# Run-out of an attention loop on one Trainium2 core: last pair scaled by tile on two engines, turned into other PSUM banks, last group's products in a bank of their own

**Profile.** How to read it: one execution, slowest core, us unless ns; L and a number is a source line. 1 busy time by engine, 2 the same in 40 slices (tenths; PEclk the granted TensorE clock), 3 DMA queues, 4 the chain that set the end, 5 groups by cost and what they waited for, 6 DMA issues and landing times. The chain is left out here.

```text
span 253.3 us, 6877 instructions
## 1 busy us (share of the span) xinstructions
PE 216.9 (86%) x2468; PEld 189.6 (75%) x2468; DVE 185.6 (73%) x352; ACT 194.2 (77%) x800; POOL 109.2 (43%) x110
## 2 busy tenths in 40 slices
PE   6989984789999999999999999999689666596930
PEld 6979724787988988888898888888579554596730
DVE  6756865456879779787977878778479689689490
ACT  0765874799998999899899989989547846697660
POOL 2100010167566585756658575644201172072460
PEclk9988999799999999999999999999999999755895
DMA  8500036655464545546454552600000000000038
GB/s 131 83 13 17 10 120 212 245 191 194 150 228 166 207 148 192 189 158 232 166 201 144 192 187 104 223 4 3 3 0 3 0 3 3 1 0 0 4 62 124
DMA packets 42993, 27.30 MB, mean 108 GB/s; under 512 B 24977, under 2 KB 42943, under 8 KB 42959
## 3 DMA queue, kind: packets, MB, share of 16 engines
q1 hardware_dynamic: 37046, 26.07, 31.9%
q10 hardware_dynamic: 5784, 0.71, 1.9%
q0 software_dynamic: 128, 0.08, 0.2%
HBM read 1.36 MB, written 1.18 MB: 10 GB/s over the span
## 5 line engine op out<-in xcount | busy, mean ns | idle before, releaser
L763 ACT ACTIVATE maps<-psum,neg_max 128x96 f32<-128x96 f32 x288 | 94.8, 356 | 10.5 <-PE psum L1403 6.9
L571 POOL TENSOR_TENSOR maps<-maps,rden 128x768 f32<-128x768 f32 x36 | 53.0, 1472 | 43.6 <-DVE rden L1102 43.6
L763 ACT ACTIVATION_READ_ACCUMULATOR maps<-psum,neg_max 128x1 f32 x288 | 63.7, 221 | 0.0
L1092 DVE TENSOR_REDUCE neg_max<-psum 128x8 f32<-128x768 f32 x36 | 34.5, 958 | 28.4 <-PE psum L1377 28.4
L1114 DVE COPY turned<-psum 96x1024 f32<-96x1024 f32 x36 | 43.6, 1212 | 5.2 <-PE psum L1403 3.8
L1403 PE MATMUL psum<-ident,maps 128*96 128x128 f32 x288 | 37.5, 273 | 1.6 <-DVE turned L1114 0.8
L1403 PEld LDWEIGHTS psum<-ident,maps 128*96 128x96 f32 x288 | 31.6, 126 | 3.1 <-DVE turned L1114 1.1
L1370 PE MATMUL psum<-u_st,x_stack 128*128 128x384 f32 x72 | 25.7, 357 | 2.2 <-DMA u_st<-u_split 2.2
L1375 PE MATMUL psum<-bias_hi,token_ident 96*128 96x384 f32 x72 | 24.9, 346 | 0.0
L1372 PE MATMUL psum<-u_st,x_stack 128*96 128x384 f32 x72 | 24.9, 345 | 0.0
L1377 PE MATMUL psum<-bias_lo,token_ident 100*128 100x384 f32 x72 | 24.8, 344 | 0.0
(11 more groups left out here) (199 smaller groups left out, 437.3 us busy)
## 6 DMA issues: line engine op xcount, KB each, us to landing
u_st<-u_split SPq DMA_DIRECT2D x96, 192.0 KB
x_stack<-shared SPq DMA_DIRECT2D x40, 96.0 KB, 2.0
maps<-in_x SPq DMA_DIRECT2D x8, 144.0 KB, 3.5
x_stack<-shared SPq DMA_DIRECT2D x4, 144.0 KB, 2.1
out_y<-maps SPq DMA_DIRECT2D x6, 96.0 KB, 3.1
out_y<-maps ACTq DMA_DIRECT2D x6, 96.0 KB, 3.5
bias_lo<-gate_sb SPq DMA_DIRECT2D x24, 18.0 KB
x_stack<-shared SPq DMA_DIRECT2D x4, 48.0 KB, 1.9
```

The source lines that it names most:

```text
L571: pool.tensor_tensor(at, at, rden[:, rows, :].unsqueeze(3).to_broadcast([P, 2, H, N]), ALU.mult).then_inc(probs_ready, 1)
L763: e = act.activation(probs[:, t // 2 % SLOTS, t % 2, h], bank_s[t % 4][:, h * N:(h + 1) * N], ACT.Exp, bias=neg_max[:, t % BODY, h:h + 1], ...
L1092: dve.tensor_reduce(neg_max[:, rows_of(k), :], scores.rearrange("p r (h k) -> p r h k", h=H), AX.X, ALU.max, negate=True).then_inc(max_rea ...
```

**Starting point.**

- median of 3 runs: 256.99 us (256.97 to 257.11)
- the profiled execution: 255.07 us
- its span: 253.3 us
- mean granted clock of TensorE: 0.939 of 2.4 GHz
- busy in the span: TensorE 216.9 us (86%), ScalarE 194.2 (77%), VectorE 185.6 (73%), GpSimd 109.2 (43%)
- chain that ended last, read back to: 182.67 us

**Task.**

```python
# layer 0: attention along rows, 4 heads of 32
xn = layernorm(groupnorm(x))
scores = einsum('bihqk', q, k) + tri_bias + mask_bias        # 96 rows x 4 heads x 96 x 96
a = softmax(scores, axis=-1)
o = einsum('bihqk,bikhd->biqhd', a, v) * sigmoid(xn @ wg + bg)
x = x + o @ wo + bo
# layer 1: triangle product
zn = layernorm(groupnorm(x))                                 # needs sums over all of x
x = x + gate * (layernorm(einsum('bikh,bjkh->bijh', a1, b1)) @ z_w + z_b)
```

**Patch.** Six things are edited:

1. The last pair (35) is scaled by tile: VectorE inverts the sums of tile 70 in step 35, behind those of pair 34, and GpSimd scales that tile alone (128 x 384). VectorE inverts those of tile 71 behind the copy of pair 33, waits for its own inverse, and scales that tile itself; both stand in step 35 ahead of o 21 and y 20.
2. The last pair is turned into banks 4 and 5 (`turning_bank`), so its transposes don't wait for the copy of pair 34. It waits for all exponentials, for GpSimd's tile and for VectorE's.
3. Group 23's products (values and output weights) go to bank 3 (`out_bank`). Values of pair 35 no longer wait for y 21, the output products of group 23 not for y 22, and o 23 not for the output products of group 22.
4. The gate product of group 23 moves from step 37 to step 36, ahead of the last pair's transposes, with a wait for o 21.
5. The residual's transposes move: quad 0 behind the last pair's transposes (step 37), quad 1 to the end of step 37, quad 2 to the end of step 38, and quads 3, 4 and 5 behind the mean (`RES_EARLY` = 3). ScalarE copies quads 0 and 1 behind the table load, and quad 2 between the two last squares.
6. The 6 unread products ahead of y 23 are gone.

```diff
@@ -282,6 +282,7 @@
...
     probs_ready = sem("probs_ready")
+    last_scaled = sem("last_scaled")
     v_done = sem("v_done")
...
@@ -340,6 +341,8 @@
...
+        if k >= PAIRS:
+            return BLOCKS - 1 if k == PAIRS else None
         g = group_at(k, 1, -1)
...
@@ -392,12 +395,19 @@
...
-    RES_EARLY = 4
-    RES_BANKS = 4
+    RES_EARLY = 3
...
-        return 4 + q % RES_BANKS
+        return (6, 7, 4, 5, 7, 4)[q]
+
+    def turning_bank(j):
+
+        return 4 if j == PAIRS - 1 else 2
+
+    def out_bank(g):
+
+        return banks[3] if g == BLOCKS - 1 else bank_o
...
@@ -565,10 +575,11 @@
...
             if live(k - 1):
-                at = probs[:, (k - 1) % SLOTS]
-                rows = slice(2 * (k - 1) % BODY, 2 * (k - 1) % BODY + 2)
+                tiles = 1 if k == PAIRS else 2
+                at = probs[:, (k - 1) % SLOTS, 0:tiles]
+                rows = slice(2 * (k - 1) % BODY, 2 * (k - 1) % BODY + tiles)
                 pool.wait_ge(rden_ready, k)
-                pool.tensor_tensor(at, at, rden[:, rows, :].unsqueeze(3).to_broadcast([P, 2, H, N]),
+                pool.tensor_tensor(at, at, rden[:, rows, :].unsqueeze(3).to_broadcast([P, tiles, H, N]),
                                    ALU.mult).then_inc(probs_ready, 1)
...
@@ -793,9 +804,6 @@
...
                 value_copy(value_group(k))
-            for q in (2 * (k - PAIRS), 2 * (k - PAIRS) + 1):
-                if 0 <= q < RES_EARLY:
-                    res_copy(q)
             if k % (2 * SPAN) == 2 * SPAN - 1 and SQUARE_LAG <= k < PAIRS:
...
@@ -819,7 +827,10 @@
...
         load_table(2, ACT.Sqrt)
+        res_copy(0)
+        res_copy(1)
         square_outputs(QUADS - 1, slice(BLOCKS - 4, BLOCKS - 1))
+        res_copy(2)
         square_outputs(QUADS, slice(BLOCKS - 1, BLOCKS))
...
@@ -1096,10 +1107,14 @@
...
                 minus_max(k + 1)
-            if live(k - 1):
+            if 0 < k < PAIRS:
...
                 dve.reciprocal(rden[:, rows_of(k - 1), :], den[:, rows_of(k - 1), :]).then_inc(rden_ready, 1)
+            last = rows_of(PAIRS - 1)
+            if k == PAIRS - 1:
+                dve.wait_ge(exp_done, TILES - 1)
+                dve.reciprocal(rden[:, last.start, :], den[:, last.start, :]).then_inc(rden_ready, 1)
             g = u_group(k)
...
@@ -1111,21 +1126,30 @@
...
                 need(dve, pv_done, j - 1)
+                first = turning_bank(j) * BANK
                 dve.tensor_copy(turned[0:N, :, 2 * (j % SPAN):2 * (j % SPAN) + 2].rearrange("p h n t -> p n h t"),
-                                psum[0:N, 2 * BANK:4 * BANK].rearrange("p (n h t) -> p n h t", n=2, h=H)).then_inc(t_ready, 1)
+                                psum[0:N, first:first + 2 * BANK].rearrange("p (n h t) -> p n h t", n=2, h=H)).then_inc(t_ready, 1)
+            if k == PAIRS - 1:
+                dve.wait_ge(exp_done, TILES)
+                dve.reciprocal(rden[:, last.stop - 1, :], den[:, last.stop - 1, :]).then_inc(rden_ready, 1)
+                at = probs[:, (PAIRS - 1) % SLOTS, 1]
+                dve.wait_ge(rden_ready, PAIRS + 1)
+                dve.tensor_tensor(at, at, rden[:, last.stop - 1, :].unsqueeze(2).to_broadcast([P, H, N]),
+                                  ALU.mult).then_inc(last_scaled, 1)
             y, g = y_group(k), o_group(k)
-            if y is not None:
+            if y is not None and g != BLOCKS - 1:
                 dve.wait_ge(y_done, y + 1)
...
                 dve.scalar_tensor_tensor(o_sb[:, g % 2].rearrange("p i q -> p (i q)"),
-                                         g_sb[:, g % 2].rearrange("p i q -> p (i q)"), 1.0, bank_o[:, 0:GN],
+                                         g_sb[:, g % 2].rearrange("p i q -> p (i q)"), 1.0, out_bank(g)[:, 0:GN],
                                          ALU.add, ALU.mult).then_inc(o_ready, 1)
             if y is not None:
-
-                dve.scalar_tensor_tensor(x_t[:, y, :], bank_o[:, GN:GN + N], bo_col[:, 0:1], input_t[:, y, :],
+                if g == BLOCKS - 1:
+                    dve.wait_ge(y_done, y + 1)
+                dve.scalar_tensor_tensor(x_t[:, y, :], out_bank(y)[:, GN:GN + N], bo_col[:, 0:1], input_t[:, y, :],
                                          ALU.add, ALU.add, accum_out=token_sums[:, y:y + 1]).then_inc(y_added, 1)
...
@@ -1200,7 +1224,12 @@
...
-            need(pe, res_copied, q + 1 - RES_BANKS)
+            if q in (1, 2):
+                pe.wait_ge(y_added, 4 * q + 4)
+            elif q > RES_EARLY:
+                pe.wait_ge(res_copied, q - 2)
+            if q == 2:
+                pe.wait_ge(t_ready, PAIRS)
             for n in range(4):
...
@@ -1381,12 +1410,6 @@
...
                 scores_of((2 * k + 2, 2 * k + 3))
-            for q in (2 * (k + 1 - PAIRS), 2 * (k + 1 - PAIRS) + 1):
-                if 0 <= q < RES_EARLY:
-
-                    pe.wait_ge(exp_done, TILES + q - 3)
-                    pe.wait_ge(y_added, 4 * q + 4)
-                    res_transposes(q)
             g = u_group(k)
...
@@ -1396,12 +1419,20 @@
...
             if live(j):
-                need(pe, t_ready, j)
-                pe.wait_ge(probs_ready, j + 1)
+                if j < PAIRS - 1:
+                    need(pe, t_ready, j)
+                    pe.wait_ge(probs_ready, j + 1)
+                else:
+                    pe.wait_ge(exp_done, TILES)
+                    pe.wait_ge(probs_ready, PAIRS)
+                    pe.wait_ge(last_scaled, 1)
                 for n in range(2):
                     for h in range(H):
-                        mm = pe.transpose(bank_t[n][0:N, h * P:(h + 1) * P], probs[:, j % SLOTS, n, h, :], ident[:, :])
+                        mm = pe.transpose(banks[turning_bank(j) + n][0:N, h * P:(h + 1) * P], probs[:, j % SLOTS, n, h, :],
+                                          ident[:, :])
                 mm.then_inc(t_done, 1)
+                if j == PAIRS - 1:
+                    res_transposes(0)
             j = k - PV_BEHIND
...
@@ -1409,29 +1440,36 @@
...
                     need(pe, o_ready, rows[0][0])
-                need(pe, y_added, ys_before(k))
+                if j < PAIRS - 1:
+                    need(pe, y_added, ys_before(k))
+                else:
+                    pe.wait_ge(t_ready, PAIRS - 1)
                 for g, i in rows:
...
                         probs_t = turned[:, h, tiles.start + i, 0:N] if i < TILES_OF else turned[:, h, tiles, N:P]
-                        mm = pe.matmul(bank_o[h * C:(h + 1) * C, i * N:(i + 1) * N],
+                        mm = pe.matmul(out_bank(g)[h * C:(h + 1) * C, i * N:(i + 1) * N],
                                        values[:, g % V_SLOTS, i, h * C:(h + 1) * C], probs_t, start=True, stop=True)
...
                     pe.wait_ge(rows_copied, 16 * (GROUP - 1))
-                    idle_products(IDLE_BANKS[0], IDLE[6])
                 pe.wait_ge(o_ready, y + 1)
-                need(pe, y_added, y)
+                if y < BLOCKS - 1:
+                    need(pe, y_added, y)
                 for i in range(GROUP):
-                    mm = pe.matmul(bank_o[i * C:(i + 1) * C, GN:GN + N], wo_t[:, :], o_sb[:, y % 2, i, :],
+                    mm = pe.matmul(out_bank(y)[i * C:(i + 1) * C, GN:GN + N], wo_t[:, :], o_sb[:, y % 2, i, :],
                                    start=True, stop=True)
                 mm.then_inc(y_done, 1)
+            if PAIRS < k < STEPS - 1:
+                res_transposes(k - PAIRS)
             if k % SPAN == 0 and value_group(k) is not None:
...
             if g is not None:
+                if k == PAIRS:
+                    pe.wait_ge(o_ready, g - 1)
                 gate_projection(g)
...
```

**Outcome.** Change in run time: -0.59%.

The changed kernel took 254.33 us, the median of 22 runs (253.87 to 256.82), beside 256.06 us of the kernel before (22 runs, 254.74 to 259.75). The ratio is 0.9941, 95% interval 0.9921 to 0.9962: faster by 0.97 to 2.02 us. The profiled execution took 254.50 us, with a span of 252.6 us.

A forecast was written before the change was run, and what follows sets the result against it. The run-out was taken as bound by a ring of transposes and copies through two banks, then one serial string of values, o, y and square. Gain 1.22 - 0.25 = 0.97 us; 256.99 - 0.97 = 256.0 us, range 254.9 to 256.8.

The forecast's parts named there:

- (a): Residual's transposes out of steps 35 and 36: pair 33's copy at 175.10 instead of 175.26, gain 0.16 us.
- (b): VectorE's new work in step 35: scaling 0.80 us, between bounds 0.55 and 1.27; y 20 ends 0.78 us late.
- (c): Step 36: pair 34's copy waits for y 20, starting at 177.90 instead of 178.35; last transposes at 178.74.
- (d): Last pair: transposes at 178.74 instead of 179.62, overlapping pair 34's copy by 0.4 us only; their copy gains 0.94 us.
- (e): Behind the last pair's copy: values of pair 35 gain 1.16 us, y 23's products gain 1.61 us.
- (f): ScalarE's last squares: quad 2's copy in front of the last gives back about 0.4 us; the sum gains 1.22 us.
- One sign of being wrong: Near the run-out's end: quad 2's transposes still running when o 23 is done; no size given.
- (g): Between mean and centering: one more quad on TensorE gives back 0.18 to 0.35 us, taken as 0.25.
- Contention: Rival at VectorE's scaling: 1.27 us instead of 0.80, gain only 0.4 us, total 256.6, no change; chance 0.14.
- The clock didn't fall in the run-out: Denies a rival: TensorE at 1.2 GHz in the centering, up to 5.5 us more, total 261.5; chance 0.07.
- the rival of the moved stretch: Triangle products, coming 1 us earlier, keep 2.4 GHz for a while: up to 2 us more won, 254.0; chance 0.06.

The follow-up runs named there:

- experiment 10: Changed kernel, but GpSimd starts its tile of the last pair only after VectorE has scaled the other; VectorE's scaling 0.56 us, run-out 13.60 us.
- experiment 5: Changed kernel with the last pair turned into banks 2 and 3 again, its transposes waiting for pair 34's copy; run-out 14.19 us.
- experiment 2: Changed kernel with the last pair's scaling wholly as before, both tiles in one GpSimd instruction; run-out 13.85 us, median 254.54 us.
- experiment 1: Changed kernel, but GpSimd scales the whole last pair early and VectorE scales nothing; run-out 13.14 us, median 253.97 us.
- 7 to 12: First two: residual quads 0 and 1 again ahead of pair 34's transposes, on the changed kernel and on that of experiment 1; run-out 13.84 us each.
- experiments 3: Changed kernel with ScalarE's copy of quad 2 behind the last square instead of in front; run-out 13.51 us, median 254.50 us.
- experiment 4: Changed kernel with GpSimd scaling the whole last pair early and quad 2's copy behind the last square; run-out 12.82 us, median 254.80 us.
- experiment 9: Changed kernel with the six unread products back ahead of y 23; run-out 13.97 us.
- experiment 12: Kernel before with only the residual's move and the filler gone, group 23's gate product not moved; run-out 14.91 us.
- experiment 11: Kernel before with only the residual's move, the move of group 23's gate product and the filler gone; run-out 14.14 us.

**Why the prediction was right, and where it failed.**

**The timeline held.** Set against the last maximum, the forecast put the last transposes at 7.43, their copy at 8.49, the values of pair 35 at 10.33, the sum at 13.59 us. Measured: 7.58, 8.66, 10.60 and 13.84. The slips are 0.15 to 0.27 and come mostly from two hand-overs on TensorE, each taken 0.11 short: from the start of pair 33's values to the gate product (0.47, taken as 0.36), and from the end of o 22 to the values of pair 35 (0.25, taken as 0.14). (a) held: pair 33's copy 0.10 earlier. (b) held with its value: scaling 0.80 us, and experiment 10 shows 0.24 of contention in it. The value was chosen between two bounds, and its reason doesn't hold: GpSimd's half lay beside VectorE's scaling for 0.39 us, not for most of its length. That it came out to the hundredth is luck. (c) and (d) held, with the reason given there: y 20 holds TensorE's step 36, and own banks are worth only 0.35 us (experiment 5). (e) and (f): the first square starts 1.06 us earlier and the sum 0.97; the forecast had 1.37 and 1.22. The copy in front of the last square gives back 0.33, forecast about 0.4.

One sign of being wrong did appear: quad 2's transposes (183.03 to 183.67) were still running when o 23 was done at 183.54. It cost nothing that shows, as y 23's products started 0.15 us behind o 23.

**(g) was too dear.** The fourth quad's transposes delay the centering by 0.10 us, not 0.25: twelve transposes take 1.49 us where eight took 1.06, and the slack took most of it. The error has the opposite sign of the one in (f). The forecast of 0.97 us was for the centering, and there the traces show 0.97 - 0.10 = 0.87. That the local time gained 0.97 us too is chance: its own forecast was 1.22.

**The step that failed** is the one from the profiled execution to the median: "The median of the runs lies 1.92 above that execution, and I take the gain over as it is: 256.99 - 0.97 = 256.0." I took the three runs of 256.97 to 257.11 for the kernel's time because they agreed. With 19 further runs of the same kernel eleven of the 22 lie under 256 us and nine above 256.9. The kernel has no single time, and three runs that agree can all lie at one end. From the profiled execution the same gain gives 255.07 - 0.97 = 254.1, and the profiled execution after took 254.50. The forecast of 256.02 missed the 254.33 by 1.69 us. Of that, 0.93 is the base: 256.99 where the 22 runs have 256.06. The other 0.76 is that the median fell by 1.73 us and not by 0.97, and its cause stays open (below).

**What the two ends are.** The profiles show one thing that differs. These windows (busy time by stretch, PE, PEld, DVE, ACT, POOL, then granted clock) are of the early part of two executions, experiment 2 first and experiment 1 second; in it both kernels are the same:

```profile
14.00:24.00 10.00, 8.74 (x63) 8.13 (x61) 5.33 (x13) 5.22 (x11) 0.00 (x0) 0.83 0.06 13
38.00:51.00 13.00, 8.64 (x50) 8.04 (x51) 6.42 (x13) 6.97 (x29) 1.37 (x2) 0.87 0.67 224
```

```profile
14.00:24.00 10.00, 9.05 (x52) 8.65 (x52) 4.43 (x12) 4.41 (x10) 0.00 (x0) 0.66 0.06 14
38.00:51.00 13.00, 9.92 (x41) 8.97 (x41) 6.99 (x15) 5.41 (x18) 1.03 (x2) 0.61 0.62 208
```

In the first the last maximum starts at 171.28 us, in the second at 173.14. The granted clock was lower in both stretches of the second, and the loop began later: its first maximum starts at 46.00 us in the first and at 47.79 in the second, so nearly all of the difference is there by then. Over the 14 profiled executions (before, after and the twelve of the experiments) the last maximum starts between 171.23 and 173.14 us. The two with means of 0.66 and 0.61 in these stretches are the two at 173.11 and 173.14; with 0.83 and 0.87 (before, after, experiments 2 and 7 to 12) it lies between 171.28 and 171.97; with 0.83 and 0.61 (experiment 5) it is at 172.52. But with 0.83 and 0.74 it is at 171.23 and 171.74 (experiments 3 and 4), so the clock of these stretches goes with most of the difference and not with all. Thus up to 1.9 us of an execution's time is settled before the changed code is reached. The median fell by 1.73 us, of which the trace puts 0.97 into the run-out, less 0.10 at the centering. The other 0.86 fits a luckier draw of the early stretches. Two things on record speak for it. The same kernel before had medians of 256.99, 256.06 and 256.43 us (3, 22 and 35 runs), so a median alone moves by that much. And the 22 runs after fall into 17 of 253.87 to 254.82 and 5 of 256.10 to 256.82; the median of the 17 lies 1.03 us below that of the 11 runs before under 256 us (254.21 and 255.24), near the 0.87 of the traces. What differs besides is how often the low times came, 17 and 11 of 22. Whether that was luck, or the change makes them more frequent, isn't shown, as those runs have no traces here. In the same way experiment 4's median of 254.80 hides a run-out that is 1.02 us shorter than the changed kernel's.

**The rivals.** Contention was real, at 0.24 us and not 0.72: in the row of 1.66 us that gave its upper bound the two instructions lay side by side for 0.85 us, here for 0.39. The row of 0.94 wasn't VectorE by itself, as the prediction has it: GpSimd started 0.15 us later and was the one to lose (experiment 10). The 0.92 at 222.86 had GpSimd beside it too, from 222.34 to 223.37. The clock didn't fall in the run-out. The Trainium skill (TensorE: Matmul & The Clock Gate, Part 1) says that the throttled clock is the default and that activity lifts it, and by that the filler had a value. No run here shows one: the clock stayed at 1.00 from 171 to 194 us without it, and experiment 9 lost 0.13 us with it. The measured 254.33 us lies nearest to the rival of the moved stretch (254.0), but not by its mechanism. These stretches of the changed kernel answer:

```profile
182.00:184.00 2.00, 1.91 (x53) 1.43 (x53) 0.84 (x5) 0.54 (x2) 0.00 (x0) 1.00 0.04 8
...
208.00:213.00 5.00, 4.58 (x80) 3.61 (x72) 4.09 (x5) 2.82 (x5) 1.95 (x2) 0.69 0.01 3
...
218.00:219.00 1.00, 1.00 (x6) 1.00 (x7) 0.00 (x0) 0.63 (x2) 0.00 (x0) 0.50 0.00 0
```

The stretch at 1.2 GHz around the triangle products moved along with the work (219 to 236 us before, 218 to 235 after) and won nothing. A new dip at 208 to 213 us (0.69, before 1.00) cost little: 67.3 us from the sum to the end against 67.2. It also came in experiments 3, 9, 10, 11 and 12 and not in the others, with no edit in common.

**What to carry to other kernels.**

When a stretch is bound by two engines with work of about equal length side by side, taking it from one of them shows nothing (13.84 us either way), and only both together show it (13.14): test such parts in pairs before calling one worthless. When two engines can get in each other's way, look at which starts first and how long they lie side by side. A step moved later in one engine's order can need an unrelated step moved earlier in another's: here the residual's move lost 0.10 us without the gate's (experiment 12) and won 0.67 with one product pulled ahead (experiment 11). And three runs that agree aren't the kernel's time if the clock of an early stretch differs from execution to execution; read a change of 1 us in 255 from a local time in the trace, against a mark that both kernels share.

The version of experiment 4 has the shortest run-out of all (12.82 us against 14.81 before and 13.84 after). Its ratio to before excludes 1 (0.9905 to 0.9961); that its total beats the changed kernel's isn't shown.

**What the runs showed of the hardware that I had not expected.**

- The clock of TensorE in the same code, ahead of any edit, differs between executions: 0.83 or 0.66 in 14 to 24 us, 0.87 or 0.61 in 38 to 51 us, with up to 1.9 us of difference at the last maximum.
- Late in the kernel such a difference can be as dear: in experiment 12 the clock was at 0.50 from 219 to 238 us and the time from the sum to the end was 69.5 us, where all others have 67.0 to 67.5 and were back at 1.00 by about 237. Nothing of that stretch was edited.
- A two-input VectorE instruction of 128 x 384 in SBUF took 0.56 us alone and 0.80 beside GpSimd; GpSimd's own took 0.83, alone behind it and also beside it when GpSimd started first. Of two such instructions the one that started second was the one to lose time, whichever engine it was on (GpSimd 1.66 us instead of 0.99 with VectorE first).
